# The attention loop of a fused block reordered with shorter lags between its stages, and constant TensorE products in its waits

## What was changed

- Lags shrink: rows are normalised at lag 4, routed at 5, ranked and scattered at 6; the loop has 21 steps. Turned rows go to `ps_r` instead of `ps_t`.
- The normalised row moves from VectorE to ScalarE, as does the copy of `o_sb` of even units; scale and add of `x1` move from GpSimd to VectorE (two instructions a batch each for scale and add).
- Queries are spread in two masked copies of 128 partitions instead of four of 32, and the scores are four products of 64 x 256 columns instead of two of 128 x 512.
- `scores(0)` comes after the turn of the maxima instead of before the cumulative sum. Weight pieces of the first expert are split in the gate chain (all eight high parts and five low parts; three low parts in steps 0 to 2).
- The exponential of unit u+1 is made in step u. The gelu table is loaded by hand at the end of ScalarE's loop.
- `keep_clock(n, bank)` issues n products of `identb` and `mask` whose result nobody reads.

```diff
+            def keep_clock(n, bank):
+                for _ in range(n):
+                    mm(bank, identb[:, :], mask[:, :], start=True, stop=True, skip_group_check=True)
...
-            scores(0)
-
+            pe.wait_ge(consts, 2)
+            keep_clock(6, ps_s[:, 0:512])
             pe.wait_ge(logf_ready, 1)
-            pe.wait_ge(consts, 2)
...
+            keep_clock(3, ps_s[:, 0:512])
             pe.wait_ge(acol_ready, 1)
...
+            keep_clock(6, ps_s[:, 0:512])
             pe.wait_ge(m_scanned, 1)
...
+            scores(0)
+            keep_clock(5, ps_a[:, 512:1024])
             pe.wait_ge(mtok_ready, 1)
...
+                    keep_clock(4, ps_a[:, 0:512])
                     pe.wait_ge(rows_in, 96)
...
             def attend(u):
+                if u >= 1:
+                    pe.wait_ge(oT_copied, u)
+                keep_clock(1, ps_o[:, :])
                 pe.wait_ge(c_ready, u + 1)
...
+            log_decay(0)
+            for step in range(STEPS):
                 if 0 <= step - 1 < UNITS:
                     attend(step - 1)
                 if 1 <= step < UNITS:
                     scores(step)
+                if step + 1 < UNITS:
+                    log_decay(step + 1)
+                if step == UNITS:
+                    keep_clock(4, ps_s[:, 0:512])
                 if 0 <= step - 1 < UNITS:
                     turn_back(step - 1)
+                if step == UNITS:
+                    keep_clock(6, ps_s[:, 0:512])
+                if (b := batch_at(step, 6)) is not None:
                     pe.wait_ge(picked, b + 1)
...
+                if (b := batch_at(step, 5)) is not None:
                     pe.wait_ge(rowT_ready, b + 1)
...
                     last.then_inc(router_done, 1)
+                    if step >= UNITS:
+                        keep_clock(8, ps_s[:, 0:512])
...
+                if (b := batch_at(step, 4)) is not None:
+                    pe.wait_ge(row_ready, b + 1)
...
+                    last.then_inc(row_turned, 1)
+                    if step >= UNITS:
+                        keep_clock(4, ps_s[:, 0:512])
...
+            keep_clock(6, ps_s[:, 0:512])
+            pe.wait_ge(placed, NBATCH)
+            keep_clock(34, ps_s[:, 0:512])
             turn_slots(0)
...
-                for j in range(HPC):
-                    last = nc.scalar.activation(q_diag[DH * j:DH * (j + 1), u % 2, :, j, :],
-                                                xcT[DH * j:DH * (j + 1), u, 0:KC, :], ACT.Copy)
-                    last.then_inc(q_ready, 1)
+                for a in range(2):
+                    last = nc.scalar.activation(q_diag[:, u % 2, :, a, :], xcT[:, u, 0:KC, :], ACT.Identity,
+                                                scale=q_side[:, a:a + 1])
+                last.then_inc(q_ready, 1)
...
                 for k in range(KC):
-                    last = mm(ps_s[:, k * 512:(k + 1) * 512], xcT[:, u, KC + k, :],
-                              q_diag[:, u % 2, k, :, :].rearrange("p j s -> p (j s)"), start=True, stop=True)
+                    for g in range(2):
+                        half = slice(64 * g, 64 * (g + 1))
+                        at = g * 512 + k * 2 * P
+                        last = mm(ps_s[:, at:at + 2 * P], xcT[half, u, KC + k, :],
+                                  q_diag[half, u % 2, k, :, :].rearrange("p j s -> p (j s)"), start=True, stop=True,
+                                  skip_group_check=True)
...
+                    for i in range(2):
+                        last = nc.scalar.activation(row[:, b % ROWS, i, 0:D], x_all[:, 2 * b + i, :], ACT.Identity,
+                                                    bias=nb_1[:, i:i + 1], scale=rs_1[:, i:i + 1])
+                    last.then_inc(row_ready, 1)
...
+            for step in range(STEPS):                    # VectorE, after cmat of the step
+                if (b := batch_at(step, 2)) is not None:
+                    earlier_keys(b)
+                if (b := batch_at(step, 6)) is not None:
+                    slots_of(b)
+                if (b := batch_at(step, 2)) is not None:
+                    heads_joined(b)
+                if (b := batch_at(step, 3)) is not None:
+                    x1_of(b)
+                if (b := batch_at(step, 5)) is not None:
+                    routing(b)
+                if step < 3:
+                    first_low([5 + step])
...
-                b = batch_at(step, 9) if step < UNITS + 1 else batch_at(step, 10)
+                if step == UNITS + 1:                    # GpSimd
+                    scatter(5, [1])
+                if (b := batch_at(step, 6)) is not None:
+                    scatter(b, [0])
...
+                if (b := batch_at(step, 6)) is not None and b != 5:
+                    scatter(b, [1])
```

More of the change, by code:

```diff
@@ L151, in build_program @@
         rs_1 = sb("rs_1", [P, 2], F32, first)
+        nb_1 = sb("nb_1", [P, 2], F32, first)
         den = sb("den", [P, 2, NH], F32, first)
@@ L245, in build_program @@
         UNITS = NT
-        STEPS = UNITS + 8
+        STEPS = UNITS + 5
         NSMALL = 8
@@ L401, in decayed_keys, with scatter @@
                                         ALU.mult).then_inc(kdec_ready, 1)
+            def scatter(b, halves):
+                pool.wait_ge(placed, b + 1)
+                if b == 0:
+                    pool.wait_ge(pads_out, 16)
+                for i in halves:
+                    for k in range(2):
+                        c = 2 * i + k
+                        nc.gpsimd.indirect_dma_start(
+                            slots, bass.IndirectOffsetOnAxis(ap=slot_i[:, b % 2, c:c + 1], axis=0),
+                            row[:, b % ROWS, i, :], None, bounds_check=E * CAP - 1, oob_is_err=False,
+                        ).then_inc(rows_out[b % 2], 16)
             decayed_keys(0)
             decayed_keys(1)
-            for step in range(STEPS + 1):
+            for step in range(STEPS):
                 if (b := batch_at(step, -3)) is not None and b >= 2:
                     decayed_keys(b)
+                if (b := batch_at(step, 3)) is not None:
+                    pool.wait_ge(x1_stats, b + 1)
+                    if b >= 1:
+                        pool.wait_ge(row_ready, b)
+                    link(nc.gpsimd.tensor_scalar(rs_1[:, :], mv_1[:, :, 1], LN_EPS, None, ALU.add))
+                    link(nc.gpsimd.tensor_tensor(rs_1[:, :], rs_1[:, :], eps_half[:, 0:2], ALU.pow))
+                    for i in range(2):
+                        last = nc.gpsimd.tensor_scalar(nb_1[:, i:i + 1], mv_1[:, i, 0:1], rs_1[:, i:i + 1], -1.0, ALU.mult, ALU.mult)
+                    last.then_inc(x1_rstd, 1)
+                if step == UNITS + 1:
+                    scatter(5, [1])
+                if (b := batch_at(step, 6)) is not None:
+                    scatter(b, [0])
                 if (b := batch_at(step, 2)) is not None:
@@ L518, in _ @@
             diag_queries(1)
+            first_high(range(3, 5))
             act.wait_ge(exps_in, 1)
@@ L522, in _, with pair_exp, decay_exp @@
             nc.scalar.activation(kfac[:, :], kfac[:, :], ACT.Exp).then_inc(factors_ready, 1)
[L524 to L532, removed]
+            first_high(range(5, PIECES))
+            def pair_exp(b):
+                act.wait_ge(picked, b + 1)
+                nc.scalar.activation(gexp[:, b % 2, :], gdiff[:, b % 2, :], ACT.Exp).then_inc(gexp_ready, 1)
+            def decay_exp(u):
+                act.wait_ge(log_done, u + 1)
+                if u >= 2:
+                    act.wait_ge(c_ready, u - 1)
+                nc.scalar.activation(decay[:, u % 2, :], ps_a[:, :], ACT.Exp).then_inc(exp_done, 1)
+            decay_exp(0)
+            for step in range(STEPS):
+                if (b := batch_at(step, 5)) is not None:
                     act.wait_ge(row_turned, b + 1)
@@ L541, in _ @@
                     nc.scalar.activation(oT_sb[:, :], ps_o[:, :], ACT.Copy).then_inc(oT_copied, 1)
+                if (b := batch_at(step, 4)) is not None:
+                    act.wait_ge(x1_rstd, b + 1)
+                    if b >= ROWS:
+                        act.wait_ge(rows_out[(b - ROWS) % 2], 64 * ((b - ROWS) // 2 + 1))
+                    for i in range(2):
+                        last = nc.scalar.activation(row[:, b % ROWS, i, 0:D], x_all[:, 2 * b + i, :], ACT.Identity,
+                                                    bias=nb_1[:, i:i + 1], scale=rs_1[:, i:i + 1])
+                    last.then_inc(row_ready, 1)
+                if 2 <= step + 1 < UNITS:
+                    diag_queries(step + 1)
+                if (b := batch_at(step, 6)) is not None and b <= 5:
+                    pair_exp(b)
+                if step + 1 < UNITS:
+                    decay_exp(step + 1)
                 if (b := batch_at(step, 0)) is not None:
@@ L592, in _ @@
             nc.vector.memset(gw_all[:, :, :], 0.0)
+            for j in range(HPC):
+                for a in range(2):
```

(105 more changed lines are left out.)

230 lines of the change are left out of this document (78 added, 152 removed).

## The computation

```python
# x, ctx: (8, 256, 256) f32; 8 heads of 32; 8 experts, top 2, capacity 512, hidden 1024
q, k, v = layernorm(x), ctx, ctx
ig, fg = concat(q, k, v) @ igate_w.T + igate_b, concat(q, k, v) @ fgate_w.T + fgate_b
cs = cumsum(log_sigmoid(fg))
log_D = where(tril, cs[:, None] - cs[None, :], -inf) + ig
m = max(log_D); C = (q_h @ k_h.T / sqrt(32)) * exp(log_D - m)
h = (C / (max(|sum C|, exp(-m)) + 1e-6)) @ v_h            # joined over heads
x = x + (h - mean) / sqrt(var + 1e-5) * ln_scale
y = layernorm(x); top 2 of y @ Wr + br, softmax over the 2 = gates
x = x + sum over the 2 experts of gate * (gelu(y @ W1 + b1) @ W2 + b2)   # slots in token order, 512 each
```

## Baseline

| what | before |
|---|---|
| median of 3 runs | 399.27 us (398.55 to 399.28) |
| profiled execution, its own time | 399.98 us |
| its span | 398.2 us |
| PE, DVE, ACT, POOL busy | 322.0, 243.9, 199.9, 217.1 us |
| granted clock by stage | 0 to 36 us 0.99; 36 to 54 us 0.50; 54 to 80 us 0.97; 80 to 146 us 1.00; 146 to 160 us 0.68; 160 to 200 us 0.50; 200 to 398 us 0.97 |
| PE busy from 200 to 398 us | 186.2 of 198 us |
| ACT, one `q_diag` piece / `decay` / `oT_sb` / `rowT` | 0.41 / 1.02 / 0.59 / 0.60 us |
| DVE, `cmat` / one `h_sb` L716 / one `f_sb` / `o_sb` copy | 1.22 / 0.44 / 0.43 / 0.43 us |
| PE, one product of `identb` and `mask` (512 columns), clock 1.00 / 0.50 | 0.27 / 0.49 us in the chain |
| POOL, square root for `rs` (add, power) | 0.22 + 0.72 us |

### One profiled run, no edit

One profiled execution on the slowest core, in us unless ns is written; L12 is line 12 of the kernel. 1 busy time (PEld: TensorE's weight loads), 2 busy tenths in 40 slices (PEclk: granted clock), 3 DMA queues, 4 the chain that ended last, 5 costly groups with the idle time before them and its releaser, 6 DMA issues.

```text
span 398.2 us, 6255 instructions
## 1 busy us (share of the span) xinstructions
PE 322.0 (81%) x2097; PEld 259.2 (65%) x2097; DVE 243.9 (61%) x648; ACT 199.9 (50%) x381; POOL 217.1 (55%) x273
## 2 busy tenths in 40 slices
PE   0798398988889883330599999999999999999970
PEld 0665264555646562220389999899999999998870
DVE  7641436789999997760157655676665666666410
ACT  1354258766575530000266666566666566665700
POOL 5260601445456684577056258486575947665670
PEclk9997579999999995555589999999999999999995
DMA  6930290000021212441744455346444553100120
GB/s 200 356 101 2 95 339 16 28 26 28 1 81 41 69 54 78 142 157 45 227 142 121 158 147 173 116 136 191 134 159 122 173 165 101 48 20 2 46 68 13
DMA packets 34248, 43.00 MB, mean 108 GB/s; under 512 B 4354, under 2 KB 27600, under 8 KB 34088
## 3 DMA queue, kind: packets, MB, share of 16 engines
q1 hardware_dynamic: 28648, 32.84, 27.0%
q0 software_dynamic: 4608, 9.53, 7.2%
q10 hardware_dynamic: 960, 0.23, 0.3%
HBM read 30.71 MB, written 14.81 MB: 114 GB/s over the span
## 4 chain that ended last, share of the span: by engine, by line
PE 61%; issue 9%; ACT 8%; DVE 8%; POOL 6%; DMA 5%; SPq 1%; POOLq 0%; ACTq 0%; DVEq 0%
PE ps_s L1058 23%; PE ps_a L1075 10%; PE ps_f L1075 5%; PE ps_o L1075 5%; POOL slots L431 4%; ACT q_diag L493 4%; DMA x_all<-in_x_dram 3%; PE ps_s L892 2%; PE ps_x L969 2%; DVE row L732 2%; PE ps_x L1037 2%; PE ps_a L1089 1%; ACT oT_sb L541 1%; PE ps_a L942 1%; PE ps_a L945 1%
## 5 line engine op out<-in xcount | busy, mean ns | idle before, releaser
L827 DVE TENSOR_TENSOR w_lo<-w_raw,w_hi 128x512 fp32r<-128x512 f32 x56 | 43.1, 769 | 59.3 <-ACT w_hi L578 59.3
L572 ACT ACTIVATE g_f<-ps_s,b_cols 128x512 f32<-128x512 f32 x64 | 44.1, 689 | 62.5 <-PE ps_s L1058 62.3
L457 POOL DMA_INDIRECT acc<-out_dram,token x32 | 36.2, 1132 | 32.0 <-DMA out_dram<-res,token 21.6
L1058 PE MATMUL ps_s<-x_hi,w_hi 128*128 128x512 f32 x128 | 52.3, 409 | 0.7 <-DVE x_lo L791 0.7
L834 DVE TENSOR_TENSOR g_lo<-g_f,g_hi 128x512 fp32r<-128x512 f32 x64 | 49.2, 768 | 5.2 <-ACT g_hi L582 5.2
L1058 PE MATMUL ps_s<-x_hi,w_lo 128*128 128x512 f32 x128 | 51.4, 402 | 0.0
L1058 PE MATMUL ps_s<-x_lo,w_hi 128*128 128x512 f32 x128 | 51.4, 402 | 0.0
L467 POOL DMA_INDIRECT out_dram<-res,token x32 | 33.7, 1053 | 31.4 <-DVE res L818 24.3
L431 POOL DMA_INDIRECT slots<-row,slot_i x32 | 31.9, 998 | 21.3 <-DVE row L778 13.2
L582 ACT ACTIVATE g_hi<-g_f 128x512 fp32r<-128x512 f32 x64 | 39.8, 622 | 0.3
L578 ACT ACTIVATE w_hi<-w_raw 128x512 fp32r<-128x512 f32 x56 | 34.8, 621 | 0.0
(11 more groups left out here) (214 smaller groups left out, 785.8 us busy)
## 6 DMA issues: line engine op xcount, KB each, us to landing
w_raw<-in_L_ffn_W_dram SPq DMA_DIRECT2D x64, 256.0 KB, 3.0
slots<-pad_row SPq DMA_DIRECT2D x1, 4160.0 KB, 14.9
xg<-slots SPq DMA_DIRECT2D x7, 520.0 KB, 3.9
x_all<-in_x_dram SPq DMA_DIRECT2D x4, 512.0 KB, 9.4
c_all<-in_ctx_dram SPq DMA_DIRECT2D x4, 512.0 KB, 9.7
out_dram<-x_all SPq DMA_DIRECT2D x8, 256.0 KB, 2.1
b_b<-in_L_ffn_b_dram SPq DMA_DIRECT2D x1, 1024.0 KB, 6.9
xg<-slots SPq DMA_DIRECT2D x4, 130.0 KB, 2.2
```

Of the source, the lines that this page charges most:

```text
L457: nc.gpsimd.indirect_dma_start(acc[:, t, :], None, out_rows, bass.IndirectOffsetOnAxis(ap=token[:, e % 3, t:t + 1], axis=0), bounds_check= ...
L572: nc.scalar.activation(g_f[:, g % 3, :], ps_s[:, (g % 2) * CAP:(g % 2 + 1) * CAP], ACT.Gelu, bias=b1_cols[:, g:g + 1]).then_inc(gelu_done, 1)
L827: nc.vector.tensor_tensor(w_lo[(e + 1) % 2][:, j, :], w_raw[:, j, :], w_hi[(e + 1) % 2][:, j, :].bitcast(F32), ALU.subtract).then_inc(w_lo ...
L1058: last = mm(bank, a, b[:, s, k, :], start=(n == 0), stop=(n == 3 * KC - 1))
```

## Forecast, written ahead of the run

The prediction took the start of the experts' first product, behind gate chain, loop and tail, as what counts, with late loop steps bound by VectorE and experts by PE. Sum: 399.3 - 28 - 3 - 3 - 3 = 362 us, range 353 to 373.

## Timing with the edit

Change in run time: -6.2%.

The changed kernel takes 375.48 us (median of four runs, 372.86 to 378.56) against 399.27 us; the ratio is 0.938 with a 95% interval of 0.931 to 0.945. Run once more, beside a kernel before of 399.77 us, it took 374.74 us, ratio 0.939 (0.933 to 0.944). An execution over 1.5% above the fastest of its kernel counts as slow and stays out of the ratios, though not out of the medians: one of the four here (378.56 us), two of four with the rows on VectorE (the profiled one among them), four of ten with rows and x1 back. The profiled execution took 372.86 us, its span is 371.1 us.

The account below looks back on a forecast made before the run.

Parts of the forecast that it names:

- which `cmat` was the last: End of the loop: the cmat at 131.68 us, ending at 132.9, was taken for the last unit's.
- New tail: From the end of the last unit's cmat to the last scatter's landing: 28.5 us against 57.2, so about -28 us.
- Loop: Late steps bound by VectorE, which sheds some 1.3 us a batch; with ScalarE's early query copies, together -3 us.
- Gate chain: Ahead of the loop: scores(0), 3.78 us at half clock, leaves it; -3 us, products at full clock included.
- Experts: Last stage: PE-bound and unchanged, but started at full clock instead of half and with its table loaded: -3 us.

## Review

### Why the prediction was wrong

The time was forecast as 362 us (353 to 373) and measured as 375.5; the direction held, the size didn't.

**The step that failed: which `cmat` was the last.** `cmat` is VectorE's product of scores and decay, one for each of the 16 units. The forecast took the one at 131.68 us for the last unit's and read 57.2 us from its end to the landing of the last scatter. It was the third from the end; the last began at 144.57 us. By the same measure the tail before was 44.3 us, and the loop from first to last `cmat` 93.0 us, not 80. From there the forecast took -28 us for the tail and -3 us for the loop, and so placed the end of the new loop at 127 us; it ends at 133.3 us. The wrong start is worth 12.9 us, and the loop gave 6.2 us of it back by gaining 9.2 us instead of 3, so 6.4 us of the miss are left here. A count of the `cmat` instructions would have shown it. With the right one, and its terms added right (below), the same forecast would have read 399.3 - 3 - 13.8 - 3 - 3 = 376.5 us, close to the measured 375.5 partly by luck, since the loop's term was 6.2 us too small and the tail's and the experts' 0.9 and 1.7 us too large.

**New tail.** Put at 28.5 us from the end of the last `cmat` to the last landing, it measured 31.4. The forecast's own terms add up to 30.5, so 2.0 of the 2.9 us are a wrong addition. The constant products lie in the measured time too: with all of them taken out the stretch from last `cmat` to last scatter was 28.4 us instead of 30.3. The forecast also took twelve scatters in a row for the tail before; there were sixteen, from 168.5 to 187.8 us.

**Loop.** The forecast had VectorE bound the late loop and shed 1.3 us a batch. Its busy time in a batch fell by that, 12.3 to 11.0 us, and the batch by 1.0 us, from 13.2 and 12.9 to 12.0 us. That VectorE bounds it fits, but isn't shown: with the rows put back on VectorE a batch took about 0.4 us more for 0.6 us more of its work. The reason given, rows and a copy leaving VectorE, is only part of it. The row instruction itself had been stretched from 0.41 to 0.88 us by GpSimd's operations on x1 running beside it: with these two operations alone taken from the kernel before it took 0.41 us. And the total of -3 us missed most of the gain, 9.2 us: 4.3 us of it lie in the first four intervals between `cmat` instructions, 5.0 us behind them.

**Gate chain.** Forecast -3 us, measured -3.3 to the first `cmat`. From the sum of the gates to the first `cmat` it is 15.9 us before, 13.1 us after and 14.2 us with the products taken out; the other 0.5 us lie ahead of the gate chain.

**Experts.** Forecast -3 us for a start at full clock, measured -1.3. The start was at half clock: the granted clock was 1.00 through the last 34 products, but between 167.0 and 170.4 us PE was busy only 1.7 us, and the first six products of the experts took 0.63 to 0.76 us each, as they do with all constant products taken out. The clock came back 2.7 us after the first product, with the constant products and without; before it took 5.7 us. So the 1.3 us are not the products' work, and their cause was not tested.

**What is left.** 6.4, 2.9 and 1.7 us make 11.0 of the 10.9 us between 362 and the profiled execution's 372.9 us, with small terms of both signs beside them; the median lies 2.6 us above that, with a granted clock between 0.937 and 0.964 in the four executions.

**The main cause of the measured gain** is the smaller amount of work and waiting inside the loop, and it holds only with x1 on VectorE; the shorter routing lags add little. Four comparisons show it.

- The kernel before with the scale and add of x1 alone moved to VectorE took 396.9 us against 399.8: 2.9 us.
- The changed kernel with turn of the rows, routing, ranks and scatter put back four steps, near the old lags, took 378.4 us, 18.6 us less than that (on another chip, where the kernel before took 401.2 us). The tails of the two are alike (40.3 and 40.8 us); from the second to the last `cmat` it is 73.8 us against 88.7 (87.2 in the kernel before), PE busy 68.7 against 79.6 and VectorE 65.4 against 75.3.
- The short routing lags bring the rest, 378.4 to 375.5 us: the tail gains 10.0 us and the loop loses 6.1.
- The changed kernel with x1 alone put back on GpSimd took 404.8 us against 374.7 on the same chip, more than all of the gain. With x1, its statistics, the root and the row of a batch following each other within two steps, GpSimd's queue (four scatters of 1.28 us each, two operations of 1.28 us) and VectorE's instructions held up beside it become the chain of the loop, and a batch takes 15.9 instead of 12.0 us.

**What the products did.** With all of them taken out the kernel took 373.0 us, ratio 0.932 (0.928 to 0.936), where the changed kernel has 0.938 (0.931 to 0.945). They gain nothing that can be measured. They didn't hold the clock at the loop's start either: the first interval between `cmat` instructions ran at 1.00 and took 3.9 us in four traces with the products, and at 0.52 to 0.62, with 6.1 to 7.1 us, in four others.

**What stays open.** These 13 to 15 us of the loop are shown for the rest of the change as a whole. The forms of the scores and of the query copies, the rows and a copy on ScalarE, the weight pieces made ahead of the loop (five of eight VectorE instructions of 0.67 us and all eight ScalarE instructions of 0.63 us), the lag of the normalisation and the order of the exponentials were not tested each by itself; rows back on VectorE cost about 0.4 us a batch in a trace and nothing that the times resolve. The first four intervals between `cmat` instructions, which lie ahead of all routing, fell from 22.4 to 18.1 us; the scores' 2.0 against 1.1 us a unit and the queries' 1.7 against 0.9 would fit, and so would the granted clock of the first interval, 0.67 against 1.00, but that is argued only.

### What to carry to other kernels

Count the instances of a marker instruction before you call one the last: where a stage has n units, its n-th `cmat` ends it, and a wrong one shifts time between loop and tail. When the lags of a software pipeline are cut, ask for each stage that now falls into the same step which in-order queue it stands in; work that cost 2.9 us on GpSimd at long lags cost 30.1 us at short ones. Before crediting shorter lags with a gain, put them back alone: here what left the tail came back in large part in the loop. And compare the granted clock of a stretch before comparing its length. Constant products that hold PE's clock stand in PE's queue too: ahead of work that another engine is about to release they can cost what they save, as here (by the traces 2.7 us saved and 1.9 lost, by the times nothing).

### What the runs showed of the hardware that I had not expected

- With x1 on GpSimd, two 128x512 operations of 1.28 us a batch, VectorE instructions of 8 and 16 elements a partition took 1.28 and 1.02 us in the mean of three, at most 1.84, and 0.16 and 0.17 us without these operations. A `tensor_scalar` of 128x256 took 882 ns with them and 406 ns without. The Trainium skill, "SBUF — State Buffer", section "Who interferes with whom", names both kinds of VectorE instruction as those that share ports with GpSimd (two SBUF inputs; `tensor_scalar` where it enters a mode of two ports), and the traces agree in the times, though none shows the mode.
- In the changed kernel the granted clock was 0.50 from 170.4 us on, after PE had been busy with hardly a gap from 156 to 165.4 us, 0.1 of the next 1.6 us and 1.7 of the 3.4 us from 167.0 us. 34 products of 0.22 us did not carry it over the slots' read.
- PE's 41 matmul instructions between the first two `cmat` took 3.9 us at a granted clock of 1.00 and 7.1 us at 0.52, in kernels that have the same instructions up to there. What decides between the two was not found.
- The executions with the rows on VectorE differed by 8.9 us (371.99 to 380.91 us), the longest at a lower mean granted clock (0.933 against 0.967).
